# Cross attention in a decoder layer: value products of two pairs of heads together in every other slot, reciprocals behind the turns

### What does this kernel compute?

```python
scores = jnp.einsum('bhqd,bhkd->bhqk', q, k) * SCALE      # 16 heads, 256 queries, 256 keys
attn = jax.nn.softmax(scores, axis=-1)
out = jnp.einsum('bhqk,bhkd->bhqd', attn, v)              # heads of 64
out = out.transpose(0, 2, 1, 3).reshape(B, NQ, INNER)
return out @ w_out + b_out
```

### What was edited?

In odd slots from 3 on, TensorE now does the value products of pairs n-3 and n-2 one after the other, between the scores and the turns; the even slots have none. The turned reciprocals of a group follow the turns of the odd slot. `outputs2` of a group moves to the end of the next even slot, behind the copies of that slot's turned pair, and for the last group to the end of slot 9. ScalarE's copy of the reciprocals moves with them, VectorE's broadcast of a group's reciprocals waits until the group before has been turned, and the two banks change places in the order of use.

```diff
@@ plan
-            if n == 2:
-                o += [(u, g) for g in range(GROUPS) for u in ("r2", "o2")]
+            if n == 3:
+                o += [(u, g) for g in range(GROUPS) for u in ("o2", "r2")]
@@ TensorE
                     elif name == "attend":
+                        if n >= 3 and n % 2:
+                            values2(n - 3)
+                            values2(n - 2)
                         if 0 <= n - 1 < PAIRS:
                             turn2(2 * n - 2)
                             turn2(2 * n - 1)
-                        if n >= 2 and n % 2 == 0:
-                            shares(n // 2 - 1)
-                        if 0 <= n - 2 < PAIRS:
-                            values2(n - 2)
+                        if n >= 3 and n % 2:
+                            shares((n - 3) // 2)
@@ ScalarE
-                        if n >= 2 and n % 2 == 0:
-                            g = n // 2 - 1
+                        if n >= 3 and n % 2:
+                            g = (n - 3) // 2
@@ VectorE, sums2
                     x_next(nc.vector.reciprocal(ri2[:, :, hs], rs2[:, :, hs]))
+                    if g:
+                        dve.wait_ge(o_ready, u.o + (u.on["r2", g - 1] + 1))
@@ VectorE
-                        if n >= 3 and n % 2:
-                            outputs2((n - 3) // 2)
+                        if n >= 4 and n % 2 == 0:
+                            outputs2((n - 4) // 2)
+                        elif n == CROSS_SLOTS - 1:
+                            outputs2(GROUPS - 1)
```

### Where does the old version spend its time?

One profiled execution on the slowest core, in us unless ns is written; L12 is line 12 of the kernel. 1 busy time (PEld: TensorE's weight loads), 2 busy tenths in 40 slices (PEclk: granted clock), 3 DMA queues, 4 the chain that ended last, 5 costly groups with the idle time before them and its releaser, 6 DMA issues.

```text
span 1014.1 us, 18683 instructions
## 1 busy us (share of the span) xinstructions
PE 900.8 (89%) x6527; PEld 654.9 (65%) x6527; DVE 647.6 (64%) x2099; ACT 460.8 (45%) x1508; POOL 297.7 (29%) x297
## 2 busy tenths in 40 slices
PE   6878998999899989999999999999989978989945
PEld 4656675666567666766676667666755666778834
DVE  6555877587767766776776687758553744434426
ACT  2563564367345734672566256535642510223303
POOL 1040004421350316040504240433004206277731
PEclk9799999999999999999999999999879999999979
DMA  9970000200020001000100110010001034479666
GB/s 268 403 290 21 17 2 1 69 11 2 12 68 1 2 22 58 2 2 22 58 2 2 37 43 2 2 44 25 1 2 41 1 125 125 152 256 295 202 227 238
DMA packets 51657, 79.93 MB, mean 79 GB/s; under 512 B 7712, under 2 KB 40288, under 8 KB 51568
## 3 DMA queue, kind: packets, MB, share of 16 engines
q1 hardware_dynamic: 41072, 53.55, 16.3%
q0 software_dynamic: 8192, 16.82, 4.6%
q10 hardware_dynamic: 2304, 8.39, 2.2%
HBM read 43.05 MB, written 35.72 MB: 78 GB/s over the span
## 4 chain that ended last, share of the span: by engine, by line
PE 69%; DVE 13%; issue 6%; POOL 4%; ACT 3%; DMA 3%; ACTq 0%; POOLq 0%; DVEq 0%; SPq 0%
PE bank L726 7%; PE bank L712 6%; PE bank L770 5%; PE bank L611 5%; PE bank L678 5%; PE bank L781 5%; PE bank L689 4%; PE bank L741 4%; PE bank L557 3%; PE bank L629 3%; PE bank L923 3%; PE bank L592 3%; DVE abnl L1367 2%; POOL by_token L1186 2%; PE bank L644 2%
## 5 line engine op out<-in xcount | busy, mean ns | idle before, releaser
L998 ACT ACTIVATE prpt<-bank,nm 128x256 f32<-128x256 f32 x256 | 117.9, 472 | 105.8 <-DVE nm L1422 105.8
L989 ACT ACTIVATE prpt<-abnl,nm 128x128 f32<-128x128 f32 (+1 forms) x256 | 113.4, 444 | 17.5 <-DVE nm L1367 17.5
L1422 DVE TENSOR_REDUCE nm<-bank 128x2 f32<-128x512 f32 x128 | 82.2, 683 | 56.8 <-PE bank L726 56.8
L1145 POOL TENSOR_TENSOR rv<-va,powers 128x2 f32<-128x2 f32 x8 | 5.7, 717 | 318.2 <-DVE va L1398 318.2
L1367 DVE CUSTOM_DVE_ANT_0 abnl<-abnl,bank,nsgn 128x128 f32<-128x128 f32 (+1 forms) x256 | 91.4, 410 | 0.6 <-issue 0.3
L1133 POOL TENSOR_TENSOR rn<-ss,powers 128x64 f32<-128x64 f32 x7 | 73.8, 10544 | 34.5 <-DVE ss L1324 34.5
L1018 ACT ACTIVATE abnl<-bank 128x384 f32<-128x384 f32 x128 | 55.8, 488 | 57.5 <-PE bank L615 56.6
L1580 DVE COPY prpt<-bank 128x512 f32<-128x512 f32 x128 | 81.7, 679 | 0.0
L726 PE MATMUL bank<-kt,abnl 64*128 64x256 f32 x512 | 72.6, 401 | 2.2 <-issue 1.9
L741 PE MATMUL bank<-cst,prpt 128*128 128x128 f32 x512 | 71.7, 280 | 1.0
L741 PEld LDWEIGHTS bank<-cst,prpt 128*128 128x128 f32 x512 | 54.7, 141 | 24.5 <-ACT prpt L998 16.5
(11 more groups left out here) (217 smaller groups left out, 1846.8 us busy)
## 6 DMA issues: line engine op xcount, KB each, us to landing
slots<-zero SPq DMA_DIRECT2D x16, 512.0 KB, 14.4
by_token<-zero SPq DMA_DIRECT2D x16, 512.0 KB, 14.3
prpt<-wgu SPq DMA_DIRECT2D x32, 256.0 KB, 3.2
stage<-wdn SPq DMA_DIRECT2D x32, 128.0 KB, 3.6
abnl<-slots SPq DMA_DIRECT2D x16, 256.0 KB, 4.0
wall_s<-slots SPq DMA_DIRECT2D x16, 256.0 KB, 4.6
prpt<-by_token ACTq DMA_DIRECT2D x8, 512.0 KB, 6.1
ct<-ctxT SPq DMA_DIRECT2D x16, 192.0 KB
```

Source lines behind the costliest of these rows:

```text
L989: ins = nc.scalar.activation(pr[:, h % RING, cols], nl[:, h % RING, cols], ACT.Exp, bias=nm[:, h % RING, j:j + 1], scale=-1.0, accum_out=r ...
L998: ins = nc.scalar.activation(pr[:, h % RING, j * T:(j + 1) * T], o[:, j * T:(j + 1) * T], ACT.Exp, bias=nm2[:, h % RING, j:j + 1], scale=1 ...
```

### How fast was the old version?

| | before |
|---|---|
| median of three runs | 1016.84 us |
| profiled execution: time, span | 1015.9 us, 1014.1 us |
| TensorE (PE) busy | 900.8 us, 89% of the span |
| VectorE (DVE) busy | 647.6 us, 64% |
| ScalarE (ACT) busy | 460.8 us, 45% |
| chain that ended last: PE, DVE, issue | 69%, 13%, 6% |

### What was expected?

The prediction took TensorE to bound the cross attention and later stages: 1.1 us of wait less 0.1 us saved, about 1 us lost a group, four groups, eight sequences, about 30 us, giving 1046 us, range 1036 to 1053.

### Did it help?

Change in run time: +4.2%.

The change makes the kernel slower: 1057.57 us (median of four runs, 1056.09 to 1062.04) against 1016.36 us in the runs of before that stand beside it, a ratio of 1.0415 with a 95% interval of 1.0381 to 1.0449. The profiled execution has a span of 1056.1 us against 1014.1 us, and TensorE (PE) is as busy as before (900.5 against 900.8 us): what is added is waiting.

What follows compares the result with a forecast made beforehand.

Steps and rivals of the forecast that it cites:

- TensorE sets the pace in this stage: Cross attention: TensorE's blocks follow without a wait, starting 1.02 us apart; later stages wait for TensorE, so nothing absorbs a loss.
- bringing value products together saves about 0.1 us for two slots: TensorE in cross attention: sixteen value matmuls in a row take 1.95 us, two separate blocks 2 x 1.02 us.
- two chains: From an even slot's scores' end: next scores need the first head's bank (1.74 us), values the previous group's product (3.2 us).
- the longer chain: Values waiting for VectorE's product, 3.2 us against about 2.1 us of TensorE work: 1.1 us of wait a group.
- For the scores alone 0.7 us was forecast: Odd slot's scores: bank free 1.74 us after the even slot's scores, only 1.02 us of turns to fill it.
- a sequence loses 1 us in each of four groups, about 30 us in all: Cross attention: 1.1 us wait against 0.1 us saved; 1 us also counted at start and end, over eight sequences.
- The way in which the forecast saw the change come out not slower: Odd slot's wait hidden by earlier maxima and exponentials, leaving 32 x 0.1 us saved, about 1013.5 us; faster 0.04, same 0.03.

### Why the direction was right and the size too small

The main cause of the 41 us is that the even slots have lost their value products (a sequence's cross attention runs in ten slots, numbered from 0, with one pair of heads' scores in each of the first eight). Before, turns (the transposes of the exponentials), reciprocals and value products stood on TensorE between an even slot's scores and the next, 2.7 us (402.17 to 404.85 in one slot); now only the turns, 1.02 us. The next scores need the PSUM bank of the first head, and that comes free only after its row maximum and two exponentials, 1.99 us after the scores (420.12 to 422.11): the scores wait 0.90 us. That is shown from three sides. With the values moved together and everything else left as before, the kernel took 1043.06 us, 28 us more than before; the scores waited 1.09 us there, in part because VectorE's product and reciprocals also held the maxima up by 1.0 us. With the changed kernel's late product of a group put earlier, the scores' wait stayed at 0.90 us. With the row maxima left out as well, it fell to 0.17 us and the time to 1015.94 us, against 1003.58 us for the kernel before without maxima. Over the whole kernel these waits are 23.9 us. The second cause is that a group's product by its reciprocals now stands behind the copies on VectorE: the value products wait 20.0 us for it, 16.7 us of these in the last slot, and with the product put earlier the kernel took 1043.41 us, 12 us less when each is taken against the kernel before beside it; the falls of the clock, told below, are gone there too.

Point by point:

- That TensorE sets the pace in this stage, and nothing later absorbs a loss: right. Its busy time stayed at 900.5 us, the span grew by 42.0 us.
- That bringing value products together saves about 0.1 us for two slots: right in kind, a little low. Without row maxima two slots of the new order took 6.73 us, of which 0.24 us was still a longer step from turns to scores than the usual 1.02; that leaves 6.49 us against 6.64 us before, 0.15 us saved. The Trainium skill, TensorEngine Tiling (Array Packing), section Key Properties, says that a change of tiling mode drains TensorE. The trace agrees so far as it goes: sixteen value products in a row take 1.88 us from start to next start, two separate blocks 2.04 us; that a drain is what the 0.16 us pay for is not shown.
- That two chains end in waits, the scores' for their bank and the values' for the product of the group before, and that the longer one decides: right. In the middle groups the waits were 0.90 and 0.20 us, together the 1.1 us that was forecast for the longer chain. For the scores alone 0.7 us was forecast; the 0.2 us more is mostly the step from the last exponential to the scores, 0.25 us, which the sum left out. (The forecast took 2.04 us, read from an odd slot, for what used to stand between the scores; an even slot had 2.7 us, which changes nothing in the wait that is left.) The Trainium skill, Perfetto Trace Analysis, section Optimization Strategy, says that the same gap repeating on the engine that should be saturated can mean too little PSUM. The 0.90 us in slots 5 and 7 of every sequence, ended each time by the exponentials that free the scores' bank, is such a gap; the number of banks is the same as before, so here the order of the work made it.
- That a sequence loses 1 us in each of four groups, about 30 us in all: this term was a little too small. From the scores of slot 2 on, the four stretches of a sequence lost 1.15, 0.88, 1.00 and 1.27 us, 4.3 us in place of 4, which makes 34.7 us over the eight sequences as measured. By itself that would have given some 1051 us, against the 1046 us forecast. The first lost more than forecast because VectorE, still at copies and reciprocals, began slot 2's maxima 0.45 us after the scores' end (412.32 to 412.77) where 0.10 us is usual: the scores waited 1.23 us. The last lost more because two pairs of copies and a group's reciprocals stand on VectorE ahead of the product there, and no scores fill the time: TensorE sat idle for 2.09 us.
- That a wait costs its own length and nothing more: the forecast had no term for what a wait does to the clock, and this is the step that failed. In four of the eight sequences the granted clock fell to half after the wait of 2.09 us, and value products of 1.95 us took 2.81 to 3.58 us; up to the start of the next stage these sequences took 1.3 to 1.6 us longer than the others, 6.1 us in all. With TensorE kept busy through that wait by throwaway products, none of the sequences showed it and the kernel took 1051.82 us. That is 5.75 us less than with the change, or 3.6 us less when each is taken against the kernel before beside it; the two intervals overlap, so the time alone doesn't prove it, the traces do.

34.7 and 6.1 us are 40.8 of the 42.0 us by which the span grew. The rest is a balance of stages outside the change, whose granted clock differs from trace to trace: the stretch ahead of the last cross attention was 4.5 us shorter after the change (granted clock 0.89, before it 0.82), the experts' stage behind it 5.0 us longer (0.91, before 0.93). What moves it there was not isolated. The way in which the forecast saw the change come out not slower, maxima and exponentials running early enough to hide the wait, did not happen: after the change VectorE started an even slot's maxima 0.10 us after the scores' end (420.12 to 420.22), and the scores still waited 0.90 us.

### What carries over to other kernels?

Before moving work together on the busiest engine, write down for every short gap that this leaves which buffer the next block needs and how long the other engines take to free it: a block that looks like load may be what hides a chain. Price the ends of a software pipeline by their own instruction lists, since work of the last round piles up there in an order that the middle doesn't show. Then look at what a new wait does to the clock, not only at its own length.

### What did the runs show of the hardware?

TensorE's granted clock fell to 0.50, which is 1.2 GHz, after an idle stretch of 2.09 us between busy ones, in four sequences of eight with the same instructions; in the other four it stayed at 1.00, which is 2.4 GHz. With an idle stretch of 0.37 us (fillers) or 0.90 us (the product earlier) in the same place, slot 9 kept full clock in all eight. What decides between the four sequences and the other four was not isolated. The Trainium skill, TensorE: Matmul & The Clock Gate, section What's actually happening, says that the clock is throttled by default and that activity releases it; the full clock with the wait filled agrees with that.
